# Linear attention and mixture of experts: choices in PSUM, a softplus sum on two engines, inter-tile parts added to the sums

### What does this kernel compute?

```python
x = x + layernorm(attn(layernorm(x)))
x = x + layernorm(ffn(layernorm(x)))

def attn(x):                       # causal linear attention
    q, k = softplus(x @ Wq.T + bq), softplus(x @ Wk.T + bk)
    v = x @ Wv.T + bv
    kv = cumsum(k[:, :, :, None] * v[:, :, None, :], axis=1)
    k1 = cumsum(k, axis=1)
    num = einsum('zsD,zsDe->zse', q, kv)
    den = sum(q * k1, axis=-1, keepdims=True)
    return (num / den) @ Wo.T + bo

def ffn(x):                        # top 2 of 8 experts
    probs = softmax(x @ gate_w.T)
    p, idx = top_k(probs, 2)
    h = gelu(w1[idx] @ x + b1[idx])
    return sum((w2[idx] @ h + b2[idx]) * p)
```

### What does the change do?

- `hot` moves from SBUF to PSUM and is made from a PSUM copy of the expert numbers; its sum over the two choices is now a reduction.
- GpSimd adds only the q half of the softplus; VectorE adds the k half, whose relu ScalarE now writes back to PSUM.
- The part from earlier tiles is no longer copied into `prod`; it is added to `num` after the sum, tiles 1 and 2 in one instruction, tile 3 in another. `inter_ps` gets two buffers.
- The slot work is cut in two (`positions`, `slots_of`) and stands ahead of the output product.
- In the filling steps the bias copy and the splitting of w1 move, and the idle matmuls of one place double.

```diff
-PRODS = (0, 3, 7, 11, 15)
+PRODS = (0, 3, 6, 9, 12)
...
+        iota_ps = st_ps[:, 256:256 + E]
+        hot = st_ps[:, 256 + E:256 + E + 2 * NT * E].rearrange("p (c k e) -> p c k e", k=2, e=E)
...  ScalarE, F
-                    for k in range(2):
-                        act.activation(f_relu[:, k * S:(k + 1) * S], qk_ps[:, k * S:(k + 1) * S], ACT.Relu,
+                    for k, positive in enumerate((f_relu[:, 0:S], qk_ps[:, S:2 * S])):
+                        act.activation(positive, qk_ps[:, k * S:(k + 1) * S], ACT.Relu,
                                        bias=b_qk[:, k:k + 1]).then_inc(soft_a, 1)
...
-            run_steps(act, step, {0: bias_leading, 1: lambda: w1_leading(0), 2: lambda: w1_leading(1)})
+            run_steps(act, step, {2: lambda: w1_leading(0), 3: lambda: w1_leading(1)})
...  TensorE, prefix
                 wait(pe, m_prod, before - 2)
+                if c == 0:
+                    wait(pe, m_whole, j * 2)
+                elif c == 2:
+                    pe.wait_ge(newton["aer"], (j + OFFSETS["M"]) * 6 + 6)
+                elif c == 3:
+                    pe.wait_ge(m_whole, j * 2 + 1)
                 m = pe.matmul(k1_ps, tri_s, kt, start=True, stop=True)
...
-                    idle_products(kv_ps[1], 12)
+                    idle_products(kv_ps[1], 24)
...
                     pe.wait_ge(soft_sum, j + 1)
+                    pe.wait_ge(soft_sum_k, j + 1)
...  VectorE
-            def earlier_part(at, c):
+            def add_earlier(at, first, last):
                 if "M" in at:
-                    v.tensor_copy(prod[c % 2][:, :, :, DH], inter_ps.rearrange("p (h w) -> p h w", h=H)
-                                  ).then_inc(m_prod, 1)
+                    j, p, r = at["M"]
+                    n = last - first
+                    v.wait_ge(m_red, j * NT + last)
+                    whole = num[:, first:last].rearrange("p c h w -> p c (h w)")
+                    v.tensor_tensor(whole, whole, inter_ps[:, 0:n, :], ALU.add).then_inc(m_whole, 1)
...
-                parts = DEN if c > 0 else DH
-                v.tensor_reduce(num[:, c], prod[c % 2][:, :, :, 0:parts],
+                v.tensor_reduce(num[:, c], prod[c % 2][:, :, :, 0:DH],
...
+            def soft_plus_k(at):
+                j, p, r = at
+                hold(v, (soft_a, j * 6 + 6), (qkt_mm, j - 1), (cum, (j - 1) * NT * 2))
+                v.tensor_tensor(qkT[p][:, S:2 * S], f_ln[:, S:2 * S], qk_ps[:, S:2 * S], ALU.add).then_inc(soft_sum_k, 1)
...
-                v.tensor_tensor(hot[:], iota8[:, None, None, :].broadcast_to((P, NT, 2, E)),
+                v.tensor_tensor(hot, iota_ps[:, None, None, :].broadcast_to((P, NT, 2, E)),
...
-                v.tensor_tensor(hot_b[:], hot[:, :, 0, :], hot[:, :, 1, :], ALU.add).then_inc(route, 1)
+                    v.tensor_reduce(hot_b[:], hot.rearrange("p c k e -> p c e k"), AX, ALU.add).then_inc(route, 1)
...
-                v.tensor_tensor(psel[:], hot[:], pos[:, :, None, :].broadcast_to((P, NT, 2, E)), ALU.mult
+                v.tensor_tensor(psel[:], hot, pos[:, :, None, :].broadcast_to((P, NT, 2, E)), ALU.mult
...  VectorE, step: the order now
                     residual(Q)
+                if F:
+                    soft_plus_k(F)
                 k1_product(at, 2)
-                earlier_part(at, 2)
...
                 if R:
+                    logits_kept(R)
+                add_earlier(at, 1, 3)
+                if R:
                     largest(R)
...
                 summed(at, 3)
+                if R and not final:
+                    positions(R)
+                add_earlier(at, 3, 4)
...                 reciprocal
+                if R and not final:
+                    slots_of(R)
...                 output product o
-                if R and not final:
-                    slots_of(R)
...  GpSimd
-                    gp.tensor_tensor(qkT[p][:], f_ln[:], f_relu[:], ALU.add).then_inc(soft_sum, 1)
+                    gp.tensor_tensor(qkT[p][:, 0:S], f_ln[:, 0:S], f_relu[:, 0:S], ALU.add).then_inc(soft_sum, 1)
...
-            run_steps(gp, step, {2: lambda: w1_rest(0), 3: lambda: w1_rest(1)})
+            run_steps(gp, step, {3: lambda: w1_rest(0), 4: lambda: w1_rest(1)})
```

More of the change, by code:

```diff
@@ L139, in build @@
         rz = sb("rz", [P, B * NT])
-        hot = sb("hot", [P, NT, 2, E])
         hot_b = sb("hot_b", [P, NT, E], BF16)
@@ L210, in build @@
         apart, apart_late = ([bank[:, a + k * 3 * NT:a + (k + 1) * 3 * NT] for k in range(3)]
-                             for bank, a in ((small, D + HV), (st_ps, HV + 2 * NT * E + E)))
-        inter_ps = small[:, D:D + HV]
+                             for bank, a in ((small, D + 2 * HV), (st_ps, HV + 2 * NT * E + E)))
+        inter_ps = small[:, D:D + 2 * HV].rearrange("p (k w) -> p k w", k=2)
         logit_ps, rank_ps = (st_ps[:, a:a + NT * E].rearrange("p (c e) -> p c e", c=NT) for a in (HV, HV + NT * E))
@@ L235, in build @@
         qk_mm, v_mm, v_sb = sem("qk_mm"), sem("v_mm"), sem("v_sb")
-        soft_a, soft_sum = sem("soft_a"), sem("soft_sum")
+        soft_a, soft_sum, soft_sum_k = sem("soft_a"), sem("soft_sum"), sem("soft_sum_k")
         qkt_mm, qk_sb = sem("qkt_mm"), sem("qk_sb")
@@ L239, in build @@
         state_mm, state_sb = sem("state_mm"), sem("state_sb")
-        m_prod, m_red, m_rden, o_done = (sem(n) for n in ("m_prod", "m_red", "m_rden", "o_done"))
+        m_prod, m_red, m_whole, m_rden, o_done = (sem(n) for n in ("m_prod", "m_red", "m_whole", "m_rden", "o_done"))
         oT_mm, oT_sb, a_mm, x1_done = (sem(n) for n in ("oT_mm", "oT_sb", "a_mm", "x1_done"))
@@ L528, in step @@
                     wait(act, soft_sum, j)
+                    wait(act, soft_sum_k, j)
                     for k in range(2):
@@ L549, in step @@
                     normalise(E_AT, lambda c: xn[p][:, c, :], lambda c: xe[p][:, c, :], xn_done)
+                    if isinstance(j, int) and j == 0:
+                        bias_leading()
                 if R:
@@ L692, in prefix @@
                     wait(pe, state_sb, j * (NT - 1) + c)
-                    m = pe.matmul(inter_ps, qkT[p][:, c * P:(c + 1) * P], state[(c - 1) % 2][:], start=True, stop=True)
+                    m = pe.matmul(inter_ps[:, (c - 1) % 2, :], qkT[p][:, c * P:(c + 1) * P], state[(c - 1) % 2][:], start=True, stop=True)
                 m.then_inc(k1_mm, 1)
@@ L706, in prefix @@
                     if c == 0:
-                        wait(pe, slots, (j - OFFSETS["R"] + OFFSETS["M"] - 1) * 4 + 2)
+                        wait(pe, slots, (j - OFFSETS["R"] + OFFSETS["M"] - 1) * 4 + 3)
                     pe.matmul(st_ps[:, 0:HV], kt, vx[p][:, c, :], start=(c == 0), stop=True,
@@ L722, in logits_of @@
                 pe.wait_ge(x2T_sb, j + 1)
-                wait(pe, slots, (j - 1) * 4 + 2)
+                wait(pe, slots, (j - 1) * 4 + 3)
                 for c in range(NT):
@@ L886, in _ @@
             pe.wait_ge(m_prod, B * PRODS[NT])
+            pe.wait_ge(m_whole, B * 2)
             def tile(i, q, r):
@@ L930, in _ @@
             v.wait_ge(consts_in, n_const)
+            v.tensor_copy(iota_ps, iota8)
             v.tensor_copy(tri_b[:], tri_strict).then_inc(init, 1)
@@ L1013, in residual, with logits_kept @@
                                            xr[p][:, c, :], ALU.mult, ALU.add).then_inc(x1_done, 1)
-            def largest(at):
+            def soft_plus_k(at):
+                j, p, r = at
+                hold(v, (soft_a, j * 6 + 6), (qkt_mm, j - 1), (cum, (j - 1) * NT * 2))
+                v.tensor_tensor(qkT[p][:, S:2 * S], f_ln[:, S:2 * S], qk_ps[:, S:2 * S], ALU.add).then_inc(soft_sum_k, 1)
+            def logits_kept(at):
                 j, p, r = at
@@ L1018, in largest @@
                 v.tensor_copy(logit[:], logit_ps).then_inc(route, 1)
+            def largest(at):
+                j, p, r = at
                 hold(v, (route, j * 10 + 1), (top_kept, j))
@@ L1038, in choices, with positions @@
                 wait(v, rank_mm, j)
-                v.tensor_tensor(hot_b[:], hot[:, :, 0, :], hot[:, :, 1, :], ALU.add).then_inc(route, 1)
+                with nc.allow_low_precision(reason="zeros and ones"):
+                    v.tensor_reduce(hot_b[:], hot.rearrange("p c k e -> p c e k"), AX, ALU.add).then_inc(route, 1)
+            def positions(at):
+                j, p, r = at
+                v.wait_ge(rank_mm, j + 1)
+                v.tensor_tensor(pos[:], rank_ps, base[:, None, :].broadcast_to((P, NT, E)), ALU.add
+                                ).then_inc(slots, 1)
             def slots_of(at):
@@ L1043, in slots_of @@
                 n0 = j * 4
-                v.wait_ge(rank_mm, j + 1)
-                v.tensor_tensor(pos[:], rank_ps, base[:, None, :].broadcast_to((P, NT, E)), ALU.add
-                                ).then_inc(slots, 1)
                 v.wait_ge(slots, n0 + 1)
                 v.tensor_tensor(base[:], base[:], count_ps, ALU.add).then_inc(slots, 1)
```

(28 more changed lines are left out.)

### Where does the old version spend its time?

One profiled execution on the slowest core, in us unless ns is written; L12 is line 12 of the kernel. 1 busy time (PEld: TensorE's weight loads), 2 busy tenths in 40 slices (PEclk: granted clock), 3 DMA queues, 4 the chain that ended last, 5 costly groups with the idle time before them and its releaser, 6 DMA issues. The chain is left out here.

```text
span 662.0 us, 15977 instructions
## 1 busy us (share of the span) xinstructions
PE 559.6 (85%) x3990; PEld 452.2 (68%) x3991; DVE 515.7 (78%) x1609; ACT 470.3 (71%) x1513; POOL 454.4 (69%) x356
## 2 busy tenths in 40 slices
PE   8689999899989899999889999989999999993000
PEld 7445565556556566655579999989999999993000
DVE  2889999999999999999985666675565555552898
ACT  7788798898888898885346886545555555552895
POOL 0479666898898988998866577777776676664000
PEclk9799999999999999999989999999999999998555
DMA  8210111122222022111042232324332222222795
GB/s 349 64 33 16 49 49 61 39 64 82 73 72 72 25 80 76 60 55 57 29 132 78 71 103 86 96 74 136 114 90 76 71 63 69 71 72 81 252 282 163
DMA packets 53048, 59.31 MB, mean 90 GB/s; under 512 B 7388, under 2 KB 42337, under 8 KB 52736
## 3 DMA queue, kind: packets, MB, share of 16 engines
q1 hardware_dynamic: 44352, 41.60, 20.9%
q0 software_dynamic: 8640, 17.06, 7.9%
HBM read 31.98 MB, written 23.37 MB: 84 GB/s over the span
## 5 line engine op out<-in xcount | busy, mean ns | idle before, releaser
L1427 POOL DMA_INDIRECT ychoice<-f_abs,dest x142 | 156.7, 1103 | 66.5 <-issue 53.1
L1380 POOL DMA_INDIRECT bucket<-rows,slot x128 | 126.3, 987 | 35.9 <-issue 32.0
L1369 POOL TENSOR_TENSOR kv<-qk,vx 128x1024 f32<-128x1024 f32 x64 | 125.6, 1965 | 20.9 <-PE kv_ps L702 10.6
L702 PE MATMUL kv_ps<-kv,par 128*128 128x512 f32 x256 | 122.3, 595 | 2.8 <-DVE o L1150 2.8
L1004 DVE TENSOR_REDUCE num<-prod 128x144 f32<-128x1152 f32 (+1 forms) x64 | 93.2, 1457 | 0.5
L969 DVE TENSOR_TENSOR prod<-kv_ps,qk 128x512 f32<-128x512 f32 x128 | 82.4, 680 | 3.7 <-PE kv_ps L702 3.7
L591 ACT ACTIVATE xgT_hi<-xv_ps 128x256 fp32r<-128x256 f32 x71 | 27.3, 384 | 78.3 <-PE xv_ps L784 78.3
L1269 DVE TENSOR_TENSOR f_abs<-small,prod 128x256 f32<-128x256 f32 x71 | 30.1, 424 | 55.9 <-PE small L882 55.8
L882 PE MATMUL small<-W,f_exp 128*128 x576 | 70.1, 274 | 0.7 <-DVE f_abs L1269 0.7
L882 PE MATMUL small<-W,f_ln 128*128 x560 | 68.1, 274 | 0.0
L882 PEld LDWEIGHTS small<-W,f_exp 128*128 128x128 f32 x576 | 67.3, 191 | 0.9 <-issue 0.9
(11 more groups left out here) (214 smaller groups left out, 1451.8 us busy)
## 6 DMA issues: line engine op xcount, KB each, us to landing
xe<-bucket SPq DMA_DIRECT2D x36, 132.0 KB
xn<-bucket SPq DMA_DIRECT2D x35, 132.0 KB
xe<-in_x SPq DMA_DIRECT2D x16, 256.0 KB, 3.4
xr<-in_x SPq DMA_DIRECT2D x16, 256.0 KB
x_all<-x SPq DMA_DIRECT2D x16, 256.0 KB
qkT<-ychoice SPq DMA_DIRECT2D x16, 256.0 KB, 3.3
out<-rows SPq DMA_DIRECT2D x16, 256.0 KB, 2.7
W<-in_wexp SPq DMA_DIRECT2D x1, 2584.0 KB, 11.5
```

The lines of the kernel that those rows point to most:

```text
L702: pe.matmul(kv_ps[k][:], tri_s, kv[c % 2][:, k * 512:(k + 1) * 512], start=True, stop=True).then_inc(cum, 1)
L1369: gp.tensor_tensor(kv[c % 2][:].rearrange("p (h e d) -> p h e d", h=H, d=DH), qk[p][:, c, D:2 * D].rearrange("p (h d) -> p h d", h=H)[:, : ...
L1380: gp.indirect_dma_start(out=bucket, out_offset=bass.IndirectOffsetOnAxis(ap=slot[p][:, n:n + 1], axis=0), in_=rows[p][:, n // 2, :], in_of ...
L1427: gp.indirect_dma_start(out=ychoice, out_offset=bass.IndirectOffsetOnAxis(ap=dest[q][:, k:k + 1], axis=0), in_=yv[q][:, k, :], in_offset=N ...
```

### What were the times without the change?

| | us |
|---|---|
| time, median of 3 (lowest to highest) | 663.26 (662.84 to 664.78) |
| the profiled execution: time / span | 663.77 / 662.0 |
| PE busy | 559.6 (85%) |
| VectorE (DVE) busy | 515.7 (78%) |
| ScalarE (ACT) busy | 470.3 (71%) |
| GpSimd (POOL) busy | 454.4 (69%) |

### What was expected?

The prediction took GpSimd and VectorE as both full in the steady steps, with GpSimd setting the new step near 18.9 us. Sum: 663.3 - 13 - 1 + 2 = 651.3 us; predicted 651, range 644 to 658.

### Faster or slower?

Run time went down by 1.6%.

| | before | after |
|---|---|---|
| time, median of 4 (lowest to highest), us | 663.61 (662.84 to 664.78) | 653.08 (652.71 to 653.41) |
| the profiled execution: time / span, us | 663.77 / 662.0 | 652.71 / 650.9 |
| PE / VectorE busy, us | 559.6 / 515.7 | 552.0 / 502.6 |
| ScalarE / GpSimd busy, us | 470.3 / 454.4 | 470.3 / 438.7 |

The ratio is 0.9839, 95% interval 0.9822 to 0.9855: 10.5 us faster. The forecast was 651, range 644 to 658.

The account below looks back on a forecast made before the run.

Parts of the forecast that it names:

- The main cause: Steady attention steps: GpSimd and VectorE are both full, a step lasts 20 us, and both must become shorter before it does.
- The forecast's largest term on VectorE: The hot product per step: 1.48 us, not its own work, expected to take 0.25 us in PSUM, about -1.2 us.
- GpSimd therefore sets the new step, near 18.9 us: Steady steps: GpSimd loses 1.2 us, VectorE 1.5 us, so GpSimd bounds the step; 11 steps x 1.2 = 13 us gained.
- GpSimd's half sum: GpSimd's softplus sum per step halves from 2.36 to 1.18 us, while its scatters and outer products stay.
- VectorE's terms: VectorE per step: hot -1.2, psel -0.35, copies -1.2, wide sums -0.5, softplus half +0.7, adds +0.6; net -1.95 us.
- The wait of 0.48 us: VectorE waits for the cumulative matmul once slot work no longer precedes the next step's first products; -1.95 becomes -1.5 us.
- The filling: Filling steps: moving the first w1 copy behind step 2 takes 1.9 us of ScalarE from before a softplus; perhaps 1 us gained.
- The new hand-overs: Last tile's cumulative products behind the first add, transposes behind two sums: may cost 0.2 us a step, 2 us in all.

### Why was the prediction right, and where its sum was not?

The forecast was 651 us (644 to 658) for a kernel that went from 663.6 to 653.1 us.

**The main cause: mostly right, and shown.** A full step is one of the 11 intervals between the fourth and the fifteenth output product `o`. The forecast said that GpSimd and VectorE were both full there, and that the step shortens only when both have less to do. The full step went from 20.16 to 19.25 us: 10.0 us over 11 steps, nearly the whole gain of 10.5. GpSimd was full: its half of the softplus sum takes 1.27 us where the whole took 2.36, and with the sum back on GpSimd and all else changed, the kernel took 663.0 us, its steps 20.09 us, and GpSimd waited 0.7 us in 180. But its relief is only a third of the gain: with the split of the sum alone on the old kernel the step was 19.86 us. The rest is VectorE's, though not where the forecast looked for it. With the whole change but the old copies in place of the adds the step was still 19.84 us; the adds bring the last 0.59 us, since they take 0.65 us out of VectorE's way from the first kv product to the state of the third tile. The forecast's largest term on VectorE, `hot` with 1.2 us, was for the most part a wait for the full GpSimd: with the split alone it fell by itself from 1.40 to 0.34 us, between 120 and 300 us of both traces. Its move is needed all the same: with `hot` back in SBUF and all else changed the step was 20.03 us, as `psel` then took 1.44 us ahead of the output product. Taking out the split or the move of `hot` loses nearly all that the full steps gain (0.07 and 0.12 of 0.91 us are left), so the parts must not be added up. Of the parts only the split was tried alone.

**The step that failed: "GpSimd therefore sets the new step, near 18.9 us".** The step is 19.25 us, and GpSimd waits about 0.2 us in each. A ring, a closed chain of waits through two engines, sets it: VectorE 9.91 us from the first kv product to the state of the third tile, TensorE 9.40 us from there through the logits, transposes, last tile's cumulative products, projection, ranks and q and k products to the next first kv product. Either part could be lengthened by itself, and the step followed. Making one early add 0.46 us later, without more work, left VectorE's part at 9.90 us and took TensorE's to 9.85; ten full steps became 0.43 us longer in the mean and the kernel took 660.6 us, though VectorE waits 0.65 us a step at another place. The copies in place of the adds took VectorE's part to 10.56 us and left TensorE's at 9.40; the step was 19.84 us in the mean, with GpSimd and VectorE both waiting about 0.9 us in each. By this term 13 us were forecast and 10 came. About 1 of the 3 us is GpSimd's half sum, 1.27 us and not 1.18; the rest is the step that the ring holds above GpSimd's own work.

**VectorE's terms.** `hot` in PSUM: forecast 0.25 us, measured 0.23; `psel` 0.25 and 0.21; softplus half 0.68 and 0.68; two adds 0.6 and 0.75. The forecast had seen that the time of `hot` was not its own work. What it missed is that this wait for GpSimd moves on: in the kernel before, `hot` ended 0.09 to 0.10 us behind GpSimd's outer product in each of 11 steps, however long it took. The next instruction that has to wait, a cast of four elements, went from 0.16 to 0.67 us, and to 2.5 us when GpSimd had the whole sum; it ended with GpSimd's product too. The Trainium skill, "SBUF — State Buffer", section "Who interferes with whom", says that VectorE and GpSimd share a pair of SBUF ports as an exclusive lock: VectorE's two-tensor instructions with both inputs in SBUF take part against a GpSimd instruction that reads SBUF, and so do its one-source ones in a two-port mode; those with at most one input in SBUF outside these modes, and reductions, do not. By that page the traces agree: 1475 and 609 ns became 233 and 208 with one input in PSUM, and the reduction of `prod` (128x1152), read from SBUF, took 1343 ns before and 1344 after. The same section of the Trainium skill has casts among the one-source instructions that can enter a two-port mode, which fits the stretched cast.

**The wait of 0.48 us: right size, another reason.** The forecast carried it over from a filling step, where VectorE waits for a cumulative matmul, and said that it shows once the slot work no longer stands behind the output product. It came, 0.48 us and 0.17 behind it in every full step. But in the filling step TensorE had waited 0.93 us for the output product; in the full steps it does not wait for it in 180 us, and is busy with the q and k projection until just before. The wait is what the ring leaves over on VectorE.

**The filling, the steps ahead of the first output product: forecast 1 us, worth 5.5.** With the old order of the bias copy and the w1 copies, and half the idle matmuls, in the new kernel the first output product came at 49.3 and not 43.8 us, and the kernel took 658.2 us. The forecast saw only the w1 copy of 1.9 us. By the trace the larger part is the bias copy, which held up VectorE's means of the weights: with the old order TensorE idled 5.9 us, the granted clock between 20 and 25 us was 0.52 and not 1.00, and eight transposes took 1.94 us and not 1.09. The bias copy, the idle matmuls and the w1 copies were not put back one by one.

**The new hand-overs: forecast 2 us, cost 3.1 ahead of the full steps.** In steps with little other work TensorE waits for the add of tiles 1 and 2 before it can start the last tile, up to 1.4 us, and VectorE in turn for TensorE. With the copies back in place of the adds, the fourth output product came at 96.0 and not 99.1 us. In the full steps the same wait costs nothing, since TensorE arrives after the add. There the adds save 0.59 us a step.

**A cost that the forecast put at nothing.** Added up, filling and hand-overs would bring the fourth output product 2.4 us earlier; it came 0.4 us earlier. Of the missing 2.0 us, 1.3 lie between the first and the fourth product. VectorE's half of the sum is in these intervals too: with the split alone on the old kernel they took 53.3 us and not 52.4, about 1 us more. The other 0.7 us lie ahead of the first product and are open.

So the total was right in part by luck: a gain forecast 3 us too large stood beside a filling forecast 4.5 us too small, with about 3 us of costs ahead of the full steps missing and 0.75 us gained in the last step.

**What stays open.** How low the step goes with the ring broken was not tried. By the trace, a buffer of `inter_ps` that frees the last tile from the add would still leave the ring by the state; this is an argument and not a run. The moves of `hot` and of the slot work, and the adds, were not tried alone on the old kernel.

### What carries over to other kernels?

Where two engines are both full, try parts of a change together; here the split alone gave a third of what it gave with the rest. Read a busy engine's small instructions against the same instruction elsewhere: 64 elements took 1.5 us here and 0.21 us in the stage of the expert tiles, so the rest was a wait, and it moves to the next candidate when that instruction is cured. Such a wait is no work to save: here most of it went by itself when GpSimd was relieved. When the fullest engine has been relieved, look for the ring through the in-order queues that is next (here only 0.2 us a step behind), by following one step from its first wait back to itself; an engine's waits at one place are no slack for work at another.

### What did the runs show of the hardware?

- GpSimd's own instructions did not stretch in any of the eight kernels: the outer product took 1964 to 1970 ns in the mean, whatever VectorE did beside it. Only VectorE paid.
- The wait is not tied to the size or to the kind of one line: 1403 ns on `hot` (before), 1441 on `psel` (`hot` in SBUF), 2455 on the cast (sum on GpSimd).
- In the kernel with the sum on GpSimd the cast started 0.47 us ahead of GpSimd's product, while an indirect DMA was being issued (212.34 to 213.30), and ended with the product. Why it did not run ahead of it is open: the cast of the last routed step, also beside an indirect DMA but with no product behind it, took 0.16 us.
